# Top-k cross attention: layer norm applied by ScalarE, output rows copied out of PSUM by ScalarE and divided by GpSimd

## The chip, the cores and the metric

The kernel runs on one core of a Trainium2 chip. The metric is the device time of one execution in microseconds (us), as the median of several runs. Below, PE is TensorE's matmul side, DVE is VectorE, ACT is ScalarE, POOL is GpSimd and SP is SyncE.

## What is computed

The program is a stack of transformer layers on `x` of 64 batches, 128 tokens, 128 channels in float32: layer 0 (window attention, top-k cross attention, gated MLP), two more layers with packed attention, and a mixture of experts. The change touches the top-k cross attention of layer 0 alone. Per batch it computes, with 16 heads of 8 channels and 77 context tokens:

```python
h = _ln(x) * (1 + sc_mca) + sh_mca              # layer norm without weights, eps 1e-6, then modulation
q = (h @ w_q + b_q).reshape(B, L, H, D)
k, v = split(ctx @ w_kv + b_kv)                  # 77 keys and values per batch
scores = einsum('bqhd,bkhd->bhqk', q, k) / sqrt(D)
top_s, top_i = top_k(scores, 16)                 # the 16 largest of 77, per head and query
o = einsum('bhqk,bhqkd->bqhd', softmax(top_s), v at top_i)
x = x + (o.reshape(B, L, C) @ w_co + b_co) * g_mca
```

## The kernel before

All engines run their own instruction streams, ordered among each other by semaphores that are written out by hand. `attention_phase` (line 304) builds one attention stage; it is called for the window attention and for the top-k stage (`topk` true), and the same source serves both. The `x` of all batches stays in SBUF (`x_res`).

The top-k stage works in 16 groups of 4 batches. A group has 16 units (`NS`), four per batch; a unit is 4 heads of one batch, 128 queries by 4 x 77 scores. `iterations` (line 414) runs a prologue, groups 0 and 1, a hardware loop of 7 turns with two groups each, groups 14 and 15, and a tail without units; each engine's `body` walks over the units `u` of a group, and work of neighbouring groups is hung onto certain units. For unit `u` the engines do the following.

- PE writes the scores into one of two PSUM banks (`scores`, line 888). For that it waits until ACT has read the unit before the last from the same bank (`s_exp`).
- DVE (`find_top`, line 753) finds the 8 largest per head (MAX8, line 763), does the same on the reduced scores of unit u-1 (line 768), replaces the 8 found in unit u by a very low value in `work` (MATCH_REPLACE8, line 774), and replaces the second 8 of unit u-1 (line 779).
- POOL (line 549) computes the negated scaled maximum of unit u (`scale_maximum`, line 532), which ACT needs as the bias of its exponentials, and then picks for unit u-1 (`pick`): a mask of the replaced entries (line 538) and the product of the exponentials with it (line 542).
- ACT computes four exponentials of unit u, one per head (line 636), once the maximum is there and DVE has made its first replacement. It also copies transposed probabilities (line 622) and outputs (line 629) out of PSUM.
- PE transposes the picked probabilities of unit u-3 (line 927), multiplies those of unit u-4 with the values (line 949; a column of ones in the values gives the sum of the probabilities), and once per batch transposes the output back to rows (`output_to_rows`, line 955) into the PSUM tile `r_ps`.

Once per batch, in units 1, 5, 9 and 13 (`sequence_hooks`, line 433; nine units after the batch's first unit), DVE divides the rows by their sums (`normalise`, line 783): a reciprocal of 16 sums (line 793) and a product over 128 columns (line 804), both read from PSUM. The layer norm of the group after next is spread over a group too. DVE does the statistics in units 1, 2, 3 and 5 (line 702) and the variance in unit 6 (lines 709 and 712), POOL takes the power -0.5 in unit 6 (`rstd_of`, line 526), and DVE applies mean and rstd in units 9, 10, 11 and 15 (`ln_apply`, line 719), one batch each. In unit 14 DVE adds the projected output of the group before to `x` (line 845).

An instruction stream is in order: what stands behind a waiting instruction on an engine waits with it. On POOL the order within a unit is the line quoted here:

```python
scale_maximum(i, u)      # negated maximum of unit u
pick(i, c)               # mask and product of unit c = u - 1
rstd_of(i + 2)           # only in unit 6
```

## Time and profile before

| | |
|---|---|
| Median of three runs | 3758.75 us (3745.01 to 3761.29) |
| Profiled execution | 3756.08 us, its span 3754.3 us |
| Top-k stage | from about 498 us to 1352 us of the span |
| Busy over the span | PE 85%, DVE 74%, ACT 57%, POOL 30% |
| Granted TensorE clock, mean | 0.923 of full speed |

The shares are means over stages with different limits, so the stage itself has to be read: first busy time by engine in a stretch, then who waits for whom, then the timeline. A busy time is counted from an instruction's start to its end; instructions of one engine overlap somewhat, so the distance from start to start is what one costs in a stream. In a group's row the shapes stand as out<-in.

### The profile page before, as it was taken

How to read it: one execution, taken by the hardware profiler on the slowest of the kernel's cores; microseconds unless marked ns; L12 is line 12 of the kernel's file. 1: busy time of each engine (PE TensorE's matmuls, PEld its weight loads, DVE VectorE, ACT ScalarE, POOL GpSimd, SP SyncE). 2: the span in 40 equal slices, each digit the busy share in tenths (PEclk: the TensorE clock that was granted, in tenths of full speed). 3: DMA queues.
4: the chain of work that ended last, by engine and by line, in shares of the span. 5: the costliest groups of instructions: out<-in, count | busy, mean ns of one | idle time of the engine just before them, and what ended most of it. 6: DMA issues, size and time to landing. Idle time of an engine off the chain costs nothing. (4 is left out here: it accounts for less than half of the span.)

```text
span 3754.3 us, 100095 instructions
## 1 busy us (share of the span) xinstructions
PE 3185.2 (85%) x31675; PEld 2000.9 (53%) x31675; DVE 2796.2 (74%) x12629; ACT 2144.8 (57%) x5106; POOL 1143.6 (30%) x1498
## 2 busy tenths in 40 slices
PE   3999967777777779799999988699999988789998
PEld 2454434444444457466666655466666655545555
DVE  5677769999999978488877749588877749663333
ACT  1566645555555557377766646367776656433443
POOL 2000036666666656411122115411121215300000
PEclk9999979889888889699999969799999979999999
DMA  4000000000000000244444410144444410000000
GB/s 126 13 11 11 12 9 9 7 8 8 7 7 7 5 1 0 59 103 107 106 102 102 101 26 1 43 103 106 109 103 100 105 37 1 29 17 10 12 14 14
DMA packets 137521, 164.42 MB, mean 44 GB/s; under 512 B 40982, under 2 KB 87574, under 8 KB 136726
## 3 DMA queue, kind: packets, MB, share of 16 engines
q1 hardware_dynamic: 116342, 124.21, 13.3%
q0 software_dynamic: 12160, 26.04, 2.9%
q10 hardware_dynamic: 8608, 9.18, 1.0%
q8 instruction: 198, 3.24, 0.4%
q14 instruction: 213, 1.74, 0.2%
HBM read 13.87 MB, written 4.19 MB: 5 GB/s over the span
## 5 line engine op out<-in xcount | busy, mean ns | idle before, releaser
L1253 ACT ACTIVATE attn_pT<-attn_t 128x512 f32<-128x512 f32 (+1 forms) x1024 | 555.6, 596 | 333.4 <-PE attn_t L1509 332.9
L1370 DVE TENSOR_REDUCE attn_mx<-attn_s 128x4 f32<-128x512 f32 (+1 forms) x1024 | 548.8, 577 | 148.6 <-PE attn_s L1494 147.9
L636 ACT ACTIVATE topk_prob<-topk_s,topk_nmx 128x77 f32<-128x77 f32 x1024 | 248.3, 326 | 323.6 <-POOL topk_nmx L532 214.4
L1494 PEld LDWEIGHTS attn_s<-packed_keys,packed_queries 32*128 32x128 f32 x4096 | 282.1, 193 | 163.0 <-DVE attn_mx L1370 97.2
L1494 PE MATMUL attn_s<-packed_keys,packed_queries 32*128 32x128 f32 (+1 forms) x4096 | 347.4, 291 | 13.5 <-DVE attn_mx L1370 5.5
L1175 POOL DMA_DIRECT2D packed_queries<-attn_om x256 | 142.5, 557 | 656.7 <-ACT attn_om L1246 652.9
L1534 PE MATMUL attn_o<-attn_pT,attn_vp 128*18 128x128 f32 (+1 forms) x8192 | 337.6, 285 | 0.0
L538 POOL TENSOR_SCALAR topk_mask<-topk_work 128x308 f32<-128x308 f32 x256 | 251.5, 983 | 228.4 <-DVE topk_work L779 228.1
L927 PE MATMUL topk_t<-ident,topk_prob 128*77 128x128 f32 x1024 | 189.3, 315 | 145.3 <-POOL topk_prob L542 144.0
L1509 PE MATMUL attn_t<-packed_queries,packed_keys 32*128 32x128 f32 (+1 forms) x4096 | 306.1, 268 | 0.9 <-ACT attn_pT L1253 0.9
L927 PEld LDWEIGHTS topk_t<-ident,topk_prob 128*77 128x77 f32 x1024 | 135.7, 170 | 262.4 <-ACT topk_pT L622 120.2
L917 PE MATMUL topk_s<-kbd,topk_qT 128*128 128x308 f32 x512 | 215.3, 506 | 52.0 <-ACT topk_prob L636 48.3
L1734 POOL TENSOR_TENSOR mlp_hid<-mlp_hid 128x512 fp32r<-128x512 f32 x160 | 209.9, 1312 | 156.1 <-DVE mlp_hid L1807 107.9
L1509 PEld LDWEIGHTS attn_t<-packed_queries,packed_keys 32*128 32x128 f32 (+1 forms) x4096 | 232.7, 170 | 6.3 <-ACT attn_pT L1253 3.8
L774 DVE MATCH_REPLACE8 topk_work<-topk_top,topk_s 128x77 f32<-128x77 f32 x1024 | 221.1, 227 | 0.0
L1534 PEld LDWEIGHTS attn_o<-attn_pT,attn_vp 128*18 128x18 f32 (+1 forms) x8192 | 185.8, 99 | 65.0 <-issue 46.7
L542 POOL TENSOR_TENSOR topk_prob<-topk_prob,topk_mask 128x308 f32<-128x308 f32 x256 | 213.5, 834 | 21.3
L779 DVE MATCH_REPLACE8 topk_work<-topk_top,topk_work 128x77 f32<-128x77 f32 x1024 | 216.3, 223 | 0.0
L1554 PE MATMUL attn_l<-packed_keys 128*128 128x512 f32 x576 | 207.1, 451 | 0.7 <-DVE attn_vp L1360 0.7
L763 DVE MAX8 topk_top<-topk_s 128x8 f32<-128x77 f32 x1024 | 171.7, 229 | 29.2 <-PE topk_s L917 26.8
L768 DVE MAX8 topk_top<-topk_work 128x8 f32<-128x77 f32 x1024 | 164.4, 222 | 0.0
L622 ACT COPY topk_pT<-topk_t 77x512 f32<-77x512 f32 x256 | 150.3, 587 | 23.0 <-PE topk_t L927 13.5
(289 smaller groups left out, 7465.3 us busy)
## 6 DMA issues: line engine op xcount, KB each, us to landing
packed_queries<-attn_qT SPq DMA_DIRECT2D x720, 64.0 KB, 2.2
packed_keys<-attn_kT SPq DMA_DIRECT2D x384, 64.0 KB, 2.1
packed_queries<-attn_om POOLq DMA_DIRECT2D x256, 64.0 KB, 2.4
packed_queries<-zero_rows SPq DMA_DIRECT2D x120, 128.0 KB, 2.7
packed_keys<-attn_kT SPq DMA_DIRECT2D x384, 39.0 KB, 2.2
kbd<-window_kT SPq DMA_DIRECT2D x512, 8.0 KB
kbd<-topk_kT SPq DMA_DIRECT2D x512, 4.8 KB
weights<-in_weights ACTq DMA_DIRECT2D x1, 3524.5 KB, 14.6
```

Of the source, the lines that this page charges most:

```text
L538: nc.gpsimd.tensor_scalar(mask[:, u % 2, :], work[:, u % 4, :], NEG / 2, None, ALU.is_le).then_inc(s_mask, 1)
L542: nc.gpsimd.tensor_tensor(prob[:, u % 4, :], prob[:, u % 4, :], mask[:, u % 2, :], ALU.mult).then_inc(s_picked, 1)
L636: last = nc.scalar.activation(prob[:, u % 4, h * keys:(h + 1) * keys], s_ps[:, u % 2, h * keys:(h + 1) * keys], ACT.Exp, scale=SCALE, bias ...
L774: last = nc.vector.match_replace(wk_[u % 4][:, h, :], top[:, u % 2, h, :], sc[:, h, :], NEG)
L779: last = nc.vector.match_replace(wk_[c % 4][:, h, :], top2[:, c % 2, h, :], wk_[c % 4][:, h, :], NEG)
L917: last = nc.tensor.matmul(s_ps[:, u % 2, 0:cols], qT[:, par, b * T:(b + 1) * T], r.kbd[:, HU * g:HU * g + HU, b * keys:(b + 1) * keys], st ...
L927: last = nc.tensor.transpose(t_ps[0:rows, c % 2, j * T:(j + 1) * T], prob[:, c % 4, j * rows:(j + 1) * rows], r.ident[:, :])
L1253: nc.scalar.activation(pT[0:keys, c % 2, h, :], t_ps[0:keys, h, :], ACT.Exp, scale=SCALE).then_inc(s_exp, 1)
L1370: nc.vector.tensor_reduce(mx[:, (c // 2) % 2, 2 * k + h, :], sc, AX.X, ALU.max).then_inc(s_max, 1)
L1494: last = nc.tensor.matmul(s_ps[:, h, k * KW:(k + 1) * KW], r.qp[32 * j:32 * j + 32, buf, k, b * T:(b + 1) * T], r.kp[32 * j:32 * j + 32, b ...
L1509: last = nc.tensor.matmul(t_ps[0:keys, h, k * T:(k + 1) * T], r.kp[32 * j:32 * j + 32, buf, k, b * KW:b * KW + keys], r.qp[32 * j:32 * j + ...
L1534: last = nc.tensor.matmul(o_ps[32 * k:32 * k + 18, v * T:(v + 1) * T], vp[0:keys, buf, b, k, v, a, :], pT[0:keys, c % 2, a, k * T:(k + 1) ...
```

## The change

All of it holds for the top-k stage only; the window attention goes on as before.

- The application of the layer norm moves from DVE to ACT, in the same units: `activation(Identity, scale=rstd, bias=-mean*rstd)` for each batch. In the prologue both first groups are applied by ACT, the second behind ACT's copies of the first group's projections.
- The bias for it, `nmr`, is made by POOL in unit 6, behind the power: a product of mean and rstd and a multiplication by -1, four columns each.
- The division moves from DVE to ACT and POOL. ACT copies the sums and outputs of a batch (16 heads x 9 columns) out of PSUM into `orow` (two buffers) in the same units as before. POOL then takes the power -1 of the 16 sums and multiplies; this stands behind `pick` and ahead of the next unit's `scale_maximum`.
- PE waits for ACT's copy instead of the division before it writes the PSUM tile again, and POOL's tail runs over 15 units instead of one, so that the last two batches are divided.

```diff
--- before.py
+++ after.py
@@ -369,6 +369,9 @@
         top2 = sb("top2", [T, 2, HU, 8]) if topk else None
         work = sb("work", [T, 4, cols]) if topk else None
         mask = sb("mask", [T, 2, cols]) if topk else None
+        nmr = sb("nmr", [T, G]) if topk else None
+        orow = sb("orow", [T, 2, H, VM]) if topk else None
+        minus_one = sb("minus_one", [T, H]) if topk else None
         mx = sb("mx", [T, 2, HU])
         nmx = sb("nmx", [T, 2, HU]) if topk else None
         prob = sb("prob", [T, 4, cols])
@@ -392,6 +395,8 @@
         s_top, s_cut, s_top2, s_cut2 = sem("top"), sem("cut"), sem("top2"), sem("cut2")
         s_mask = sem("mask")
 
+        s_nmr, s_rows = sem("nmr"), sem("rows")
+
         s_oT, s_otr, s_rden, s_norm = sem("oT"), sem("otr"), sem("rden"), sem("norm")
 
         s_stats, s_mv, s_var, s_rstd, s_xn = sem("stats"), sem("mv"), sem("var"), sem("rstd"), sem("xn")
@@ -405,7 +410,7 @@
         s_ctx = sem("ctx")
         s_onps, s_onT, s_pjps, s_pg, s_pgps, s_x = sem("onps"), sem("onT"), sem("pjps"), sem("pg"), sem("pgps"), sem("x")
         s_init, s_zero = sem("init"), sem("zero")
-        n_init = 3 if window or KW > keys else 2
+        n_init = 3 if window or topk or KW > keys else 2
         NV = 2 if window else 1
         QB = 16 * (H // 4 + 1 if split else H // 4)
         HB = 16 * (4 if split else H)
@@ -509,6 +514,8 @@
         def _(pool):
             nc.gpsimd.memset(vp[:, :], 0.0).then_inc(s_init, 1)
             pool.wait_ge(s_init, 1)
+            if topk:
+                nc.gpsimd.memset(minus_one[:, :], -1.0).then_inc(s_init, 1)
 
             if window:
                 nc.gpsimd.memset(vp[0:WIN, :, :, :, :, D:D + 1], 1.0).then_inc(s_init, 1)
@@ -523,7 +530,14 @@
 
             def rstd_of(g):
                 pool.wait_ge(s_var, g + 1)
+                if topk:
+                    after(pool, s_xn, g)
                 nc.gpsimd.tensor_tensor(rstd[:, :], vareps[:, :], r.neg_half[:, :], ALU.pow).then_inc(s_rstd, 1)
+                if topk:
+                    pool.wait_ge(s_rstd, g + 1)
+                    nc.gpsimd.tensor_tensor(nmr[:, :], mv[:, :, 0], rstd[:, :], ALU.mult).then_inc(s_nmr, 1)
+                    after_alone(pool, s_nmr, 2 * g + 1)
+                    nc.gpsimd.tensor_scalar(nmr[:, :], nmr[:, :], -1.0, None, ALU.mult).then_inc(s_nmr, 1)
 
             def scale_maximum(i, u):
                 n = NS * i + u
@@ -542,17 +556,32 @@
                 nc.gpsimd.tensor_tensor(prob[:, u % 4, :], prob[:, u % 4, :], mask[:, u % 2, :],
                                         ALU.mult).then_inc(s_picked, 1)
 
+            def divide_rows(i, b):
+                m = G * i + b
+                pool.wait_ge(s_rows, m + 1)
+                if b % G == 0:
+                    after(pool, s_onps, i)
+                nc.gpsimd.tensor_tensor(rden[:, b % 2, :], orow[:, b % 2, :, D], minus_one[:, :], ALU.pow
+                                        ).then_inc(s_rden, 1)
+                pool.wait_ge(s_rden, m + 1)
+                nc.gpsimd.tensor_tensor(on[:, b % G, :].rearrange("p (h d) -> p h d", d=D), orow[:, b % 2, :, 0:D],
+                                        rden[:, b % 2, :].rearrange("p (h a) -> p h a", a=1).broadcast_to([T, H, D]),
+                                        ALU.mult).then_inc(s_norm, 1)
+
             def prologue():
                 rstd_of(0)
                 rstd_of(1)
 
             def body(i, par, first, units, pre, ln):
-                for u in range(NS if units else 1):
+                for u in range(NS if units else PGT + 1):
                     if topk and units:
                         scale_maximum(i, u)
-                    c = lagged(u, 1, first, units)
+                    c = lagged(u, 1, first, units) if units or u == 0 else None
                     if topk and c is not None:
                         pick(i, c)
+                    b = sequence_hooks(u, first, units) if topk else None
+                    if b is not None:
+                        divide_rows(i, b)
                     if ln and u == AGGR:
                         rstd_of(i + 2)
 
@@ -576,6 +605,23 @@
                 if bs[-1] == G - 1:
                     last.then_inc(s_hT, 1)
 
+            def ln_apply(g, bs=range(G)):
+                if bs[0] == 0:
+                    after(act, s_xT, g)
+                    act.wait_ge(s_nmr, 2 * g + 2)
+                for b in bs:
+                    last = nc.scalar.activation(xn[:, b:b + 1, :], r.x[:, bass.ds(G * g + b, 1), :], ACT.Identity,
+                                                scale=rstd[:, b:b + 1], bias=nmr[:, b:b + 1])
+                if bs[-1] == G - 1:
+                    last.then_inc(s_xn, 1)
+
+            def rows_out(i, b):
+                m = G * i + b
+                after(act, s_norm, m - 1)
+                act.wait_ge(s_otr, m + 1)
+                nc.scalar.copy(orow[:, b % 2], r_ps[:, :].rearrange("p (h c) -> p h c", c=32)[:, :, 0:VM]
+                               ).then_inc(s_rows, 1)
+
             def keys_out(g, par):
                 if split:
                     for q in range(4):
@@ -607,10 +653,14 @@
                                      ).then_inc(s_qT, 1)
 
             def prologue():
+                if topk:
+                    ln_apply(0)
                 modulate(0)
                 keys_out(0, 0)
                 queries_out(0, 0)
                 values_out(0, 0)
+                if topk:
+                    ln_apply(1)
 
             def body(i, par, first, units, pre, ln):
                 for u in range(NS if units else PGT + 1):
@@ -654,6 +704,11 @@
                         queries_out(i + 1, 1 - par)
                     if pre and u == VP:
                         values_out(i + 1, 1 - par)
+                    b = sequence_hooks(u, first, units) if topk else None
+                    if b is not None:
+                        rows_out(i, b)
+                    if topk and ln and u in APPLY:
+                        ln_apply(i + 2, [b for b in range(G) if APPLY[b] == u])
                     if not first and u == ONT:
                         after(act, s_pgps, i - 1)
                         act.wait_ge(s_onps, i)
@@ -705,6 +760,8 @@
 
             def ln_variance(g):
                 after_alone(dve, s_stats, g + 1)
+                if topk:
+                    after_alone(dve, s_nmr, 2 * g)
                 for b in range(G):
                     last = nc.vector.bn_aggr(mv[:, b, :], stats[:, b, :])
                 last.then_inc(s_mv, 1)
@@ -809,12 +866,14 @@
             def prologue():
                 ln_stats(0)
                 ln_variance(0)
-                ln_apply(0)
+                if not topk:
+                    ln_apply(0)
                 low_keys(0)
                 low_queries(0)
                 ln_stats(1)
                 ln_variance(1)
-                ln_apply(1)
+                if not topk:
+                    ln_apply(1)
                 for w in range(NV):
                     values_out(0, 0, w)
 
@@ -834,10 +893,10 @@
                         ln_stats(i + 2, [b for b in range(G) if STATS[b] == u])
                     if ln and u == AGGR:
                         ln_variance(i + 2)
-                    if ln and u in APPLY:
+                    if ln and u in APPLY and not topk:
                         ln_apply(i + 2, [b for b in range(G) if APPLY[b] == u])
                     b = sequence_hooks(u, first, units)
-                    if b is not None:
+                    if b is not None and not topk:
                         normalise(i, b)
                     if not first and u == PGT:
                         after_alone(dve, s_pgps, i)
@@ -957,7 +1016,7 @@
                 pe.wait_ge(s_oT, m + 1)
                 if b % G == (1 if window else 2):
                     after(pe, s_x, i if b > 0 else i - 1)
-                after(pe, s_norm, m)
+                after(pe, s_rows if topk else s_norm, m)
                 for g in range(NU):
                     last = nc.tensor.transpose(r_ps[:, g * T:(g + 1) * T], oT[:, b % 2, g * T:(g + 1) * T],
                                                r.ident[:, :])
@@ -1005,7 +1064,8 @@
                         nc.tensor.matmul(l_ps[:, :], r.W(name_o), onT[:, :], start=True, stop=True
                                          ).then_inc(s_pjps, 1)
                     if not first and u == PGT:
-                        after(pe, s_norm, G * i + (1 if window else 2) if units else G * i)
+                        after(pe, s_rows if topk else s_norm,
+                              G * i + (1 if window else 2) if units else G * i)
                         pe.wait_ge(s_pg, i)
                         for b in range(G):
                             last = nc.tensor.transpose(r_ps[:, b * C:(b + 1) * C], pg[:, b * T:(b + 1) * T],
```

## Rows read from the trace of the kernel before

**Rows 1.** Busy time by engine, one turn of the loop (start:end, length, busy with counts).

```profile
core 0: us, PE busy (x) PEld busy (x) DVE busy (x) ACT busy (x) POOL busy (x), PEclk, DMA share, GB/s
725.00:828.00 103.00, 76.15 (x535) 43.33 (x536) 100.51 (x815) 60.07 (x193) 67.35 (x98) 0.88 0.03 7
```

**Rows 2.** Waits of VectorE in the stage: total us, times, longest.

```profile
DVE topk_top L763 <- PE topk_s L917: 26.8, 11, 9.5
DVE topk_rden L793 <- PE topk_r L962: 8.5, 5, 3.5
```

**Rows 3.** Timeline of VectorE: start us, us, engine, line, what, count.

```profile
570.38 0.34 DVE L719 TENSOR_SCALAR topk_xn<-x_res,topk_mv,topk_rstd 128x128 f32<-128x128 f32 x1
570.63 0.67 DVE L763 MAX8 topk_top<-topk_s 128x8 f32<-128x77 f32 x4
...
573.46 0.67 DVE L763 MAX8 topk_top<-topk_s 128x8 f32<-128x77 f32 x4
...
576.28 0.28 DVE L702 BATCH_NORM_STATS2 topk_stats<-x_res 128x6 f32<-128x128 f32 x1
576.48 0.23 DVE L793 RECIPROCAL topk_rden<-topk_r 128x16 f32<-128x16 f32 x1
...
576.96 0.67 DVE L763 MAX8 topk_top<-topk_s 128x8 f32<-128x77 f32 x4
...
592.11 0.37 DVE L709 BATCH_NORM_AGGREGATE topk_mv<-topk_stats 128x2 f32<-128x6 f32 x4
...
592.65 0.67 DVE L763 MAX8 topk_top<-topk_s 128x8 f32<-128x77 f32 x4
...
719.43 0.68 DVE L845 TENSOR_TENSOR x_res<-topk_r,x_res 128x512 f32 x1
...
720.03 0.66 DVE L763 MAX8 topk_top<-topk_s 128x8 f32<-128x77 f32 x4
```

**Rows 4.** Timeline of all engines, one handover; in brackets idle time before and its releaser.

```profile
912.44 0.98 POOL L538 TENSOR_SCALAR topk_mask<-topk_work 128x308 f32<-128x308 f32 x1 [1.47 <-DVE topk_work L779]
912.46 0.67 DVE L763 MAX8 topk_top<-topk_s 128x8 f32<-128x77 f32 x4
...
914.42 0.23 POOL L532 TENSOR_SCALAR topk_nmx<-topk_top 128x4 f32<-128x4 f32 x1
...
914.74 0.97 ACT L636 ACTIVATE topk_prob<-topk_s,topk_nmx 128x77 f32<-128x77 f32 x4 [1.83 <-POOL topk_nmx L532]
...
915.77 0.79 PE L917 MATMUL topk_s<-kbd,topk_qT 128*128 128x308 f32 x2 [0.31 <-ACT topk_prob L636]
```

**Rows 5.** Groups by line in the stage: busy us, mean ns, idle before.

```profile
L542 POOL TENSOR_TENSOR topk_prob<-topk_prob,topk_mask 128x308 f32<-128x308 f32 x256 | 213.5, 834 | 21.3
...
L532 POOL TENSOR_SCALAR topk_nmx<-topk_top 128x4 f32<-128x4 f32 x256 | 58.2, 227 | 46.4 <-DVE topk_top L763 25.7
...
L629 ACT COPY topk_oT<-topk_o 128x512 f32<-128x512 f32 x64 | 38.7, 605 | 0.8 <-PE topk_o L949 0.8
...
L572 ACT ACTIVATE topk_hT<-topk_l,mod 128x128 f32<-128x128 f32 x64 | 26.2, 478 | 9.1 <-PE topk_l L857 9.1
...
L719 DVE TENSOR_SCALAR topk_xn<-x_res,topk_mv,topk_rstd 128x128 f32 (+1 forms) x64 | 21.1, 338 | 2.4 <-POOL topk_rstd L526 2.4
```

**Rows 6.** One line's instructions: count, duration ns min/median/max, first and last start.

```profile
L526 POOL TENSOR_TENSOR topk_rstd<-topk_vareps,neg_half x16: 1006/1035/1037, 500.4 to 1211.8; 128x4 f32<-128x4 f32 x16
...
L1734 POOL TENSOR_TENSOR mlp_hid<-mlp_hid x160: 1265/1296/1523, 1369.2 to 3229.7; 128x512 fp32r<-128x512 f32 x160
```

**Rows 7.** Timeline of VectorE where the loop turns.

```profile
725.16 0.68 DVE L763 MAX8 topk_top<-topk_s 128x8 f32<-128x77 f32 x4 [1.97 <-PE topk_s L917]
```

**Rows 8.** Timeline of VectorE in the tail of the stage.

```profile
1339.32 0.26 DVE L793 RECIPROCAL topk_rden<-topk_r 128x16 f32<-128x16 f32 x1 [3.34 <-PE topk_r L962]
...
1343.39 0.26 DVE L793 RECIPROCAL topk_rden<-topk_r 128x16 f32<-128x16 f32 x1 [3.49 <-PE topk_r L962]
```

**Rows 9.** Timeline of TensorE: a slow pair of score products.

```profile
714.98 1.23 PE L917 MATMUL topk_s<-kbd,topk_qT 128*128 128x308 f32 x2
```

## The prediction

> **What bounds the kernel now.** I first read the busy time by engine in one turn of the stage's loop (two groups of 16 units) [rows 1]: of 103.0 us VectorE (DVE) is busy 100.5, TensorE (PE) 76, GpSimd (POOL) 67, ScalarE (ACT) 60. Then the waits of DVE over the whole stage [rows 2]: 26.8 us in 11 waits, 9.5 of them one wait at the start, so DVE works without a gap and sets the pace. Then DVE's own timeline [rows 3]: from one unit's first MAX8 to the next is 2.83 us in a plain unit (570.63 to 573.46), and each extra step lengthens its unit by its distance from start to start, less than its duration: an application of the layer norm 0.25 (570.38 to 570.63), a division 0.48 (576.48 to 576.96), statistics of one batch 0.20 (576.28 to 576.48), the variance 0.54 (592.11 to 592.65), the residual 0.60 (719.43 to 720.03).
>
> The view that decides the forecast is the handover around POOL [rows 4]. POOL starts the mask of unit u-1 when DVE begins unit u+1 (912.44 against 912.46); call this moment 0. The negated maximum of unit u+1 follows at 1.98, ACT's exponentials at 2.30, PE's scores two units on at 3.33, done at 4.12. They free and fill the score bank that DVE wants at the start of unit u+3, two DVE units after moment 0. So the handover takes 4.16 with 0.04 for the semaphore, DVE's two plain units take 5.64, and POOL may take 1.48 us longer before DVE waits; more if the two units hold extra steps.
>
> **What the change removes.** Of 64 divisions 62 lie inside DVE's stream (the last two in the tail): 62 x 0.49 = 30.4 us (steps of 0.48 to 0.50). Of 64 applications 56 lie in it (groups 0 and 1 run ahead of the loop): 56 x 0.25 = 14.0 us. A few waits of the division for its transposes go too, about 1.6 of the 8.5 us [rows 2]; the 6.8 of the last two, in the tail, remain [rows 8]. Removed: 46 us.
>
> **What it adds on ACT.** An application costs what the same shape with scale and bias costs there, 0.48 us [rows 5], and the copy of 144 columns lies between 0.24 us for 77 columns (four exponentials in 0.97 [rows 4]) and 0.61 us for 512 [rows 5]; I take 0.35. Per loop turn that is 8 x 0.48 + 8 x 0.35 = 6.6 us on 60 of 103 [rows 1]: hidden by ACT's idle time. The copy waits for PE's transposes, and queued behind it are ACT's next PSUM copy and exponentials; but it stands behind the unit's exponentials and is done about 1.0 after moment 0, before POOL's product at 1.9 and ACT's next exponentials at 2.3. The early release of the transposes' PSUM tile is worth nothing where PE is not the bound. I cost ACT at zero; if POOL's cover were gone, unit 9, where copy, application and the activation of line 661 stand behind one another, would show it first, by no more than the copy's 0.35 a group, 6 us in all.
>
> **What it adds on POOL.** Each division becomes a power over 16 columns and a product over 128, placed between the product of unit u-1 and the negated maximum of unit u+1, thus inside the handover. The product: 308 columns take 0.833 and 512 take 1.296 [rows 5, 6], so 2.27 ns a column and 0.134 at no columns; 128 columns make 0.43. The power appears in the trace only with 4 columns, 1.006 us at least and 1.035 at the median [rows 6]. Bounds for 16 columns: nothing per column, 1.04; four whole instructions, 4.14. I take the column view: a 4-column arithmetic instruction takes 0.227 [rows 5], so most of the 1.006 is work on the columns: (1.006 - 0.134) / 4 = 0.218 each over the product's base; 16 columns make 0.134 + 3.49 = 3.6 us. That choice carries the forecast. With two gaps of 0.08 to 0.09 (mask 0.98, product 0.83 and two gaps make the 1.98 of [rows 4]) a division holds POOL for 3.6 + 0.08 + 0.43 + 0.09 = 4.2 us.
>
> The new waits are met long before, as the order of the queues has it: POOL's division waits for the copied rows (about 0.9 early by the estimate above; the negated maximum is queued behind it) and, once per group, for PE's transposes four units back; rstd waits for the application of the group before, the variance on DVE for the negated product of the group before, both many units old. So it is POOL's own time that counts, not a wait.
>
> The Trainium skill (GPSIMD Engine Reference, Elementwise — side-by-side cycle accounting) gives about 2.6 cycles per element for a two-input instruction, at 1.2 GHz; by it (an estimate) 12 more columns add 26 ns, the power stays at 1.06 and the sum is that of the first rival below. The trace agrees with the rule for the product (2.27 ns a column); no run here shows it for a power.
>
> **The stall.** The handover becomes 4.16 + 4.20 = 8.36 after each division. DVE's two units take: behind unit 9 5.64 (stall 2.72), behind 13 with the residual 6.24 (2.12), behind 1 with two statistics 6.04 (2.32), behind 5 with the variance 6.18 (2.18). In unit 6 POOL also computes the group's rstd: power 1.04, new product and negation 0.2 each, gaps: 1.74. It comes while POOL is still late: mask of unit 5 at 6.50, product done 8.38, rstd done 10.12, maximum 10.35, exponentials 11.41, scores 12.26, while DVE, stalled once, is ready at 8.36 + 2.82 = 11.18: another 1.12. After each of these POOL is level with DVE by the next division. Sum: 16 x 2.72 + 16 x 2.12 + 15 x 2.32 + 15 x 2.18 + 13 x 1.12 = 159 us. At each of the 7 turns of the loop DVE already waits about 2.0 [rows 7], right where the stall behind unit 13 falls; I let these overlap: -14. Stalls: 145 us. What is late next is DVE's scores: the wait that is now small [rows 2] becomes the largest.
>
> **Ends.** At the start the chain power, product, negation, application is longer by about 0.6 on POOL and by 4 x (0.48 - 0.34) = 0.6 on ACT [rows 5]: +1. In the tail the last two batches, now 4.1 apart [rows 8], queue on POOL, 4.2 each, and the last one takes 4.2 and a copy where it takes 0.5 now: +4.
>
> Sum against the profiled execution (3756.1 in all, span 3754.3; the median of the three runs lies 2.7 higher, inside the noise of the forecast): 3756 - 46 + 145 + 1 + 4 = **3860 us**.
>
> **Rivals.**
> - *The power costs the same for 16 columns as for 4* (its time is a start-up). A division holds POOL 1.04 + 0.08 + 0.43 + 0.09 = 1.64; stalls are 0.16 behind unit 9 and 0.74 with the rstd: 12 us. 3756 - 46 + 12 + 1 + 1 = **3724**, faster. It decides while the power is below about 1.7 us (0.057 per added column); there the 46 us removed and the stalls balance. For it: no row shows the width's effect, and the other POOL instructions grow by 2.3 to 2.5 ns a column. Against: they don't cost 1.0 us at 4 columns, and a start-up of 0.8 us has no other instance on POOL.
> - *In between*, part start-up, part columns: power 2.3, hold 2.9, stalls 1.42, 0.82, 1.02, 0.88 and 1.12: 79, less 5 at the turns; 3756 - 46 + 74 + 4 = **3788**.
> - *Upper end*: power 4.14 adds 62 x 0.54 = 33, no overlap at the turns 14, and PE's scores more often slow (a pair is seen at 1.23 as well as at 0.79 [rows 4, 9], with a granted clock of 0.88 of the full 2.4 GHz on average [rows 1]; 75 stalls x 0.13) some 10 more: **3917**. This is a width of the forecast, not a case of its own.
>
> **How the numbers follow.** Forecast with its width (3820 to 3917): 0.60. In between: 0.23, of which 0.08 lies within 0.5% (19 us, about what a measurement of this kernel can tell from no change) and 0.15 above. Power without columns: 0.17. So faster 0.17, same 0.08, slower 0.75. The range runs from 3738, which leaves most of the flat case out, to 3905, a little below the sum of all upper terms; the forecast's own range is 3820 to 3905.
>
> **What would show it.** On POOL the power with 128x16 at 3.6 us (1.0 in the first rival), the product at 0.43; on DVE the lines of division and application gone, MAX8 waiting for the scores some 150 us where 27 stood; ACT's exponentials waiting for the negated maximum; POOL's wait for DVE's second replacement, 228 us now, shrunk. The forecast is wrong if the power is cheap, if the handover has more slack than 1.48, or if ACT's copies come late.

## Result and profile after

The changed kernel takes 3862.76 us (median of 4 runs, 3861.32 to 3868.15) where the kernel before takes 3760.02 on the same chip (4 runs, 3745.01 to 3766.77): ratio 1.028, 95% interval 1.0257 to 1.0303. The forecast was 3860. The profiled execution has a span of 3866.0 us against 3754.3, so 111.7 us are to be found.

First the busy time by engine of a long stretch of the stage, before and then after (start:end, length, busy with counts; the number behind PE to POOL is the granted clock).

```profile
600.00:1300.00 700.00, 522.98 (x3627) 294.97 (x3626) 683.03 (x5542) 407.60 (x1311) 459.48 (x670) 0.87 0.03 7
```

```profile
600.00:1300.00 700.00, 500.96 (x3202) 295.35 (x3206) 575.94 (x4749) 384.64 (x1253) 571.49 (x714) 0.77 0.02 7
```

DVE was busy without a gap (98%; [rows 1] is one turn of it) and is now idle for 18% of the time; POOL went from 66% to 82%; no engine is full any more, since POOL too still waits for DVE:

```profile
POOL topk_mask L538 <- DVE topk_work L779: 228.1, 253, 2.0
```

```profile
POOL topk_mask L552 <- DVE topk_work L836: 111.0, 117, 2.0
```

These are waits over the whole stage, before and after (total us, times, longest). The granted clock fell from 0.87 to 0.77.

The groups by line in the stage after the change (busy us, mean ns of one, idle before and its releasers) answer [rows 5, 6]:

```profile
L564 POOL TENSOR_TENSOR topk_rden<-topk_orow,topk_minus_one 128x16 f32<-128x16 f32 x64 | 187.5, 2930 | 2.1 <-ACT topk_orow L622 2.1
...
L686 ACT ACTIVATE topk_prob<-topk_s,topk_nmx 128x77 f32<-128x77 f32 x1024 | 248.6, 328 | 394.1 <-POOL topk_nmx L546 372.9 <-DVE topk_work L831 19.1 <-PE topk_t L986 0.9
...
L613 ACT ACTIVATE topk_xn<-x_res,topk_nmr,topk_rstd 128x128 f32 (+1 forms) x64 | 32.0, 509 | 7.3 <-POOL topk_nmr L540 7.3
...
L622 ACT COPY topk_orow<-topk_r 128x144 f32<-128x144 f32 x64 | 19.2, 300 | 2.4 <-PE topk_r L1021 2.3
```

The power over 16 columns takes 2.93 us, and ACT's exponentials wait 373 us for the negated maximum. DVE's MAX8 then waits for the scores ([rows 2] have 26.8 us in 11 waits; "issue" stands where the profile shows no releaser):

```profile
DVE topk_top L820 <- PE topk_s L976: 172.8, 109, 11.8
DVE topk_top L820 <- issue: 2.5, 1, 2.5
DVE topk_top L820 <- POOL topk_nmx L546: 1.2, 1, 1.2
```

One whole handover, the counterpart of [rows 4], from the timeline of all engines (start us, us, engine, line, what, count, idle before):

```profile
900.38 0.98 POOL L552 TENSOR_SCALAR topk_mask<-topk_work 128x308 f32<-128x308 f32 x1 [1.10 <-DVE topk_work L836]
...
901.44 0.84 POOL L556 TENSOR_TENSOR topk_prob<-topk_prob,topk_mask 128x308 f32<-128x308 f32 x1
...
902.23 2.93 POOL L564 TENSOR_TENSOR topk_rden<-topk_orow,topk_minus_one 128x16 f32<-128x16 f32 x1
...
905.24 0.41 POOL L567 TENSOR_TENSOR topk_on<-topk_orow,topk_rden 128x128 f32<-128x128 f32 x1
...
905.73 0.23 POOL L546 TENSOR_SCALAR topk_nmx<-topk_top 128x4 f32<-128x4 f32 x1
...
906.06 0.97 ACT L686 ACTIVATE topk_prob<-topk_s,topk_nmx 128x77 f32<-128x77 f32 x4 [4.08 <-POOL topk_nmx L546]
...
907.08 1.40 PE L976 MATMUL topk_s<-kbd,topk_qT 128*128 128x308 f32 x2 [2.64 <-ACT topk_prob L686]
...
908.58 0.68 DVE L820 MAX8 topk_top<-topk_s 128x8 f32<-128x77 f32 x4 [2.15 <-PE topk_s L976]
```

It lasts 908.58 - 900.38 = 8.20 us. [Rows 4] give 4.16 without the division; the division holds POOL 3.37 longer (the negated maximum stands 905.73 - 900.38 = 5.35 behind the mask, 1.98 before), and the score pair took 1.40 instead of 0.79: 4.16 + 3.37 + 0.61 = 8.14, and 0.06 more lies between the pair's end and the MAX8. The windows around that pair show why it was slow (clock behind the five busy times):

```profile
902.20:904.50 2.30, 2.02 (x14) 0.85 (x14) 2.30 (x20) 0.00 (x0) 2.30 (x2) 1.00 0.01 4
904.50:907.00 2.50, 0.00 (x0) 0.00 (x0) 1.93 (x18) 0.94 (x5) 2.26 (x4) 0.84 0.00 0
907.05:908.50 1.45, 1.42 (x4) 0.93 (x5) 0.00 (x0) 0.97 (x3) 1.23 (x3) 0.50 0.00 0
```

PE ran at 1.00 (2.4 GHz), had nothing to do from 904.5 to 907 because the stall holds it too, and came back at 0.50 (1.2 GHz) with the very product that DVE was waiting for. It is not so after every stall. Behind unit 5's division PE is idle as long, but the pair that ends the wait still runs at 0.80 to 1.00 in most groups and takes 0.76 to 0.91 us:

```profile
833.70 0.79 PE L976 MATMUL topk_s<-kbd,topk_qT 128*128 128x308 f32 x2 [2.66 <-ACT topk_prob L686]
```

Over the stage 71 of the 106 waits for scores above 0.3 us stand behind a slow pair (over 1.1 us).

Where the 111.7 us come from: waits for scores +147.5 between the first MAX8 and the end of the units (172.8 + 2.5 + 1.2 after; 26.8 + 2.2 of the same kinds before), the wait of the last residual in the tail 19.9 where 7.0 stood (+12.9), the division's own waits gone (-8.5 [rows 2]), and DVE work gone: the time from the first MAX8 to the start of the last residual went from 837.6 to 946.9 us, which leaves 147.5 + 12.9 - 8.5 - 109.3 = 42.6 for it. The other 2.4 lie outside this stretch.

### The profile page after: what moved, and what is told of

Its sections match the earlier page's. It is cut to its first block and busy times, and to the rows that moved or that the text cites. A ratio compares the mean times of both kernels' runs of the same rounds, so it can differ in the third digit from the quotient of the medians.

```text
span 3866.0 us, 100350 instructions
## 1 busy us (share of the span) xinstructions
PE 3236.9 (84%) x31675; PEld 2047.3 (53%) x31675; DVE 2758.4 (71%) x12437; ACT 2179.6 (56%) x5234; POOL 1362.0 (35%) x1659
## 5 line engine op out<-in xcount | busy, mean ns | idle before, releaser
L976 PE MATMUL topk_s<-kbd,topk_qT 128*128 128x308 f32 x512 | 256.9, 592 | 209.7 <-ACT topk_prob L686 207.1
L820 DVE MAX8 topk_top<-topk_s 128x8 f32<-128x77 f32 x1024 | 172.5, 230 | 177.2 <-PE topk_s L976 172.8
L986 PE MATMUL topk_t<-ident,topk_prob 128*77 128x128 f32 x1024 | 212.1, 345 | 47.2 <-POOL topk_prob L556 46.0
L986 PEld LDWEIGHTS topk_t<-ident,topk_prob 128*77 128x77 f32 x1024 | 171.3, 195 | 149.1 <-ACT topk_pT L672 86.5
L976 PEld LDWEIGHTS topk_s<-kbd,topk_qT 128*128 128x128 f32 x512 | 100.2, 244 | 272.3 <-ACT topk_prob L686 233.5
L564 POOL TENSOR_TENSOR topk_rden<-topk_orow,topk_minus_one 128x16 f32<-128x16 f32 x64 | 187.5, 2930 | 2.1 <-ACT topk_orow L622 2.1
```

What stands on the lines that cost most here:

```text
L976: last = nc.tensor.matmul(s_ps[:, u % 2, 0:cols], qT[:, par, b * T:(b + 1) * T], r.kbd[:, HU * g:HU * g + HU, b * keys:(b + 1) * keys], st ...
L986: last = nc.tensor.transpose(t_ps[0:rows, c % 2, j * T:(j + 1) * T], prob[:, c % 4, j * rows:(j + 1) * rows], r.ident[:, :])
```

## Experiments

All expectations were written before the runs; "the kernel before" ran beside each. The runs were made on several chips, on which the kernel before took 3750.5 to 3760.6 us; each ratio is against the kernel before on the same chip. In what follows a score pair is the two score products of a unit, and it is called slow above 1.1 us.

**The two halves of the change, each alone.** First the layer norm alone: the division stays on DVE (only `divide_rows`, `rows_out` and PE's waits for them are taken back).

```diff
+++ only the layer norm moved, against after
...
-                    if b is not None:
-                        divide_rows(i, b)
...
-                    if b is not None:
-                        rows_out(i, b)
...
-                    if b is not None and not topk:
+                    if b is not None:
                         normalise(i, b)
```

> Only the layer norm moves to ScalarE; VectorE divides as before. Theory A: 56 applications of 0.25 us leave VectorE (-14), GpSimd's rstd step of 1.74 us in unit 6 exceeds the slack of 1.48 by 0.26 in 13 groups (+3), start +1: about 3748 against 3760, a gain of 0.3%. Theory B: ScalarE's applications stand ahead of its exponentials and cost more than they free: at or above the kernel before, 3760 to 3790.

Measured 3753.68 us, ratio 0.9991 (0.9975 to 1.0008): no change clear of the noise, where 0.3% was expected. DVE's waits for scores are 38.9 us in 24 where 26.8 in 11 stood, 12 us more. Some 4 of these lie in the first group, some 3 at the turns of the loop (2 of them a wait that the profile before puts under "issue"), and the rest are short waits elsewhere: 14 above 0.3 us where 4 stood, each behind a slow pair, 1.27 us on average. This fits POOL steps in unit 6 that use up the slack when PE is at the lower clock; no run tests it by itself.

Then the division alone: applications on DVE as before, no `nmr`.

```diff
+++ only the division moved, against after
-                if topk:
-                    ln_apply(0)
...
-                    if topk and ln and u in APPLY:
-                        ln_apply(i + 2, [b for b in range(G) if APPLY[b] == u])
...
-                    if ln and u in APPLY and not topk:
+                    if ln and u in APPLY:
```

> Only the division moves; the layer norm is applied by VectorE as before. Theory A: the stalls behind the divisions remain, the units 10 and 11 are 0.25 us longer and cover that much of the stall behind unit 9, and the rstd step is 0.7 shorter: about 3859, within 10 us of the changed kernel. Theory B (ScalarE's queue): without the applications ScalarE's exponentials come earlier, the time falls below 3840.

Measured 3853.32 us, ratio 1.0257 (1.0225 to 1.0289), waits for scores 136.5 us in 107. So the division carries the loss, and the two halves add up: -4 and +96 us beside +103 for both, the remainder being no larger than the intervals.

**How long the power is.** The same kernel with the power over 4 or 8 of the 16 sums (the other heads are left undivided), and with the power done twice (the second result unused).

```diff
+++ power over 4 columns, against after (8 columns: 0:8)
-                nc.gpsimd.tensor_tensor(rden[:, b % 2, :], orow[:, b % 2, :, D], minus_one[:, :], ALU.pow
+                nc.gpsimd.tensor_tensor(rden[:, b % 2, 0:4], orow[:, b % 2, 0:4, D], minus_one[:, 0:4], ALU.pow
```

> The changed kernel, but GpSimd's power takes 4 of the 16 sums of a batch; the other 12 reciprocals stay at 1, so 12 of 16 heads are left undivided. Everything else stays: copy, waits, product, order. Theory A (the time the power holds GpSimd inside the handover sets the stall): the power falls from 2.93 to about 1.03 us, a division holds 1.5 instead of 3.4, the stalls behind the divisions nearly vanish, and the time falls to that of the first rival, about 3725 (3715 to 3745), 0.9% under the kernel before. Theory B (the row copies and applications on ScalarE and the new waits make the exponentials late): the power matters little, the time stays above 3830.

> The changed kernel with GpSimd's power taken of 8 of the 16 sums (the other 8 reciprocals stay at 1, so half of the heads are left undivided). With 1.037 us for 4 columns and 2.93 for 16 the power should take 0.40 + 8 x 0.158 = 1.67 us. Theory A with the measured slope between 4 and 16 columns, (3863 - 3752) / 1.89 = 59 us of time per us of power: 3752 + 0.63 x 59 = 3789 (3780 to 3800). By the prediction's own first rival, break-even at a power of 1.7 us, it would be 3757.

```diff
+++ power twice, against after
+                nc.gpsimd.tensor_tensor(spare[:, b % 2, :], orow[:, b % 2, :, D], minus_one[:, :], ALU.pow
+                                        ).then_inc(s_spare, 1)
                 nc.gpsimd.tensor_tensor(rden[:, b % 2, :], orow[:, b % 2, :, D], minus_one[:, :], ALU.pow
```

> The changed kernel with GpSimd's power of 16 columns done twice in a row. Theory A: every division holds GpSimd 3.0 us longer inside the handover, all slack is used up already, so 62 x 3.0 = 186 more: about 4049 (4030 to 4070). Theory B (order and waits, not the hold): less than half of that, below 3950.

| power per division | measured us | ratio (95%) | waits for scores in the stage |
|---|---|---|---|
| 1.04 (4 columns) | 3751.94 | 0.999 (0.997 to 1.001) | 69.0 in 57 |
| 1.67 (8 columns) | 3783.84 | 1.0054 (1.003 to 1.0078) | 86.7 in 79 |
| 2.93 (16 columns) | 3862.76 | 1.028 (1.0257 to 1.0303) | 172.8 in 109 |
| 5.83 (twice 16) | 4044.11 | 1.0767 (1.0732 to 1.0802) | 351.4 in 107 |

The durations are the groups of POOL by line in each kernel (busy us, mean ns):

```profile
L565 POOL TENSOR_TENSOR topk_rden<-topk_orow,topk_minus_one 128x4 f32<-128x4 f32 x64 | 66.3, 1037 | 4.0 <-ACT topk_orow L623 4.0
```

```profile
L565 POOL TENSOR_TENSOR topk_rden<-topk_orow,topk_minus_one 128x8 f32<-128x8 f32 x64 | 106.5, 1665 | 3.4 <-ACT topk_orow L623 3.4
```

Three widths lie on one line: (1665 - 1037) / 4 = 157 ns and (2930 - 1665) / 8 = 158 ns a column, with 0.41 us at no columns. The time follows. Against the kernel before on the same chip the four kernels stand at -5.7, +23.2, +102.7 and +293.6 us: from 1.67 to 2.93 that is 79.5 / 1.265 = 63 us for each us of power, and from 2.93 to 5.83 190.9 / 2.90 = 66. There are 62 divisions in DVE's stream: from 1.67 up each us on POOL comes back as about a us on DVE, one for one. From 1.04 to 1.67 it is 28.9 / 0.628 = 46 us per us, so at 1.04 some of the divisions are still hidden. Between the two shorter ones the line crosses the time before at about 1.2 us.

The 8-column and the doubled power came out as expected (3784 for 3789, 4044 for 4049). The 4-column kernel missed its expectation by 27 us. Its timeline shows what the sum lacked; in unit 6 POOL's steps and then a slow pair,

```profile
904.65 1.04 POOL L536 TENSOR_TENSOR topk_rstd<-topk_vareps,neg_half 128x4 f32<-128x4 f32 x1
...
905.77 0.20 POOL L539 TENSOR_TENSOR topk_nmr<-topk_mv,topk_rstd 128x4 f32<-128x4 f32 x1
...
906.13 0.23 POOL L541 TENSOR_SCALAR topk_nmr<-topk_nmr 128x4 f32<-128x4 f32 x1 [0.16 <-POOL topk_nmr L539]
...
907.79 1.39 PE L977 MATMUL topk_s<-kbd,topk_qT 128*128 128x308 f32 x2 [1.98 <-ACT topk_prob L687]
...
909.28 0.68 DVE L821 MAX8 topk_top<-topk_s 128x8 f32<-128x77 f32 x4 [1.15 <-PE topk_s L977]
```

and three units later scores that start late because PE, at the lower clock, still has other products of that unit ahead of them:

```profile
911.42 1.06 PE L1022 MATMUL topk_r<-ident,topk_oT 128*128 128x128 f32 x4
912.27 1.05 PE L977 MATMUL topk_s<-kbd,topk_qT 128*128 128x308 f32 x2
...
913.43 0.69 DVE L821 MAX8 topk_top<-topk_s 128x8 f32<-128x77 f32 x4 [1.23 <-PE topk_s L977]
```

Of its 52 waits for scores above 0.3 us 39 stand behind a slow pair.

**What the clock adds.** PE is given extra work whose result is the same (the transposes of the picked probabilities are repeated): in one run twice in every unit, in another four times, but only in those units where PE waits anyway.

```diff
+++ transposes twice in every unit, against after
-                for j in range(4):
-                    last = nc.tensor.transpose(t_ps[0:rows, c % 2, j * T:(j + 1) * T],
-                                               prob[:, c % 4, j * rows:(j + 1) * rows], r.ident[:, :])
+                for k in range(2 if topk else 1):
+                    for j in range(4):
+                        last = nc.tensor.transpose(t_ps[0:rows, c % 2, j * T:(j + 1) * T],
+                                                   prob[:, c % 4, j * rows:(j + 1) * rows], r.ident[:, :])
```

> The changed kernel, with the transposes of the probabilities done twice on TensorE (same data into the same place), 0.43 us more of matmuls a unit at full speed, off the handover. The changed kernel has a granted clock of 0.76 to 0.79 in the stage and 105 of 252 recorded pairs of score products are slow (over 1.1 us), before 0.87 and 39. Theory A (the lower clock that comes with an idler TensorE makes the handover longer, so part of the loss is its): the granted clock rises, slow pairs become fewer, and the time falls by 10 to 35 us, to 3828 to 3853. Theory C (the slow pairs cost nothing, GpSimd alone counts): the time stays at 3863 or rises.

```diff
+++ transposes four times where PE waits, against after (the rest as above)
+                for k in range(4 if topk and c >= 0 and c % 4 == 0 else 1):
```

> The changed kernel, with the transposes of the probabilities done four times (same data, same place) in units 3, 7, 11 and 15 alone, where TensorE waits 2.6 to 3.5 us for ScalarE anyway; the units in which TensorE has other work are left alone, unlike in the run that doubled all of them. Theory A (slow pairs of score products lengthen the handover): the granted clock rises from 0.77, slow pairs fall from 105 of 252, the waits behind the divisions fall by 0.3 to 0.6 us each, the time by 15 to 35 us, to 3828 to 3848. Theory C (the clock costs nothing there): 3858 or more.

In every unit: 3866.91 us, ratio 1.0305 (1.027 to 1.034), no gain where 10 to 35 us were expected. The clock of the stretch rose to 0.89 and the slow pairs fell from 108 to 55 of all 256 (the expectations count 105 of 252), but waits grew where the extra work stood ahead of the scores (in unit 1 of a group 1.4 us where 0.56 stood); the waits in total stayed (174.1). That run alone decides nothing. Only in the gaps: 3843.82 us, ratio 1.0212 (1.018 to 1.0245), 19 us better than the change. The windows and the waits of DVE:

```profile
600.00:1300.00 700.00, 549.46 (x3848) 342.66 (x3848) 586.60 (x4829) 395.40 (x1279) 583.63 (x727) 0.87 0.03 7
```

```profile
DVE topk_top L820 <- PE topk_s L976: 147.0, 116, 11.8
...
DVE topk_top L820 <- POOL topk_nmx L546: 9.8, 5, 2.0
```

The pair ahead of a wait takes 0.98 us on average (107 waits above 0.3 us, 46 slow) where it takes 1.15 in the change (106 waits, 71 slow): 0.17 x 106 = 18 us, by this estimate nearly all of the 19. More work on PE makes this kernel faster, which shows that the lower clock is a part of the loss. How large the whole part is stays open, since 46 pairs are still slow; 83 us of the loss remain in this run.

**Is it the place on POOL?** The same division, but behind the next unit's negated maximum instead of ahead of it.

```diff
+++ division behind the negated maximum, against after
                     if topk and units:
                         scale_maximum(i, u)
+                    b = sequence_hooks(u - 1, first, units) if topk and units and u > 0 else None
+                    if b is not None:
+                        divide_rows(i, b)
...
-                    b = sequence_hooks(u, first, units) if topk else None
+                    b = sequence_hooks(u, first, units) if topk and not units else None
```

> The changed kernel with the same work, but GpSimd's division stands behind the next unit's negated maximum instead of ahead of it. Theory A (the place inside the handover counts): the 0.6 to 1.3 us for which GpSimd waits there for VectorE are used, what is left of the hold makes GpSimd late for the maximum after that: each stall shrinks by 0.6 to 1.0, the time falls by 40 to 60 us to about 3815. Theory D (GpSimd's total load counts): the load is the same, the time stays within 10 us of 3863.

Measured 3861.12 us, ratio 1.0287 (1.0253 to 1.0322): the place is worth nothing, and the 3815 of theory A was wrong by 46 us. The timeline of POOL and DVE after such a division:

```profile
869.88 2.94 POOL L564 TENSOR_TENSOR topk_rden<-topk_orow,topk_minus_one 128x16 f32<-128x16 f32 x1
...
875.38 0.23 POOL L546 TENSOR_SCALAR topk_nmx<-topk_top 128x4 f32<-128x4 f32 x1
...
877.67 0.23 POOL L546 TENSOR_SCALAR topk_nmx<-topk_top 128x4 f32<-128x4 f32 x1
...
878.53 0.68 DVE L823 MAX8 topk_top<-topk_s 128x8 f32<-128x77 f32 x4 [1.49 <-PE topk_s L979]
...
883.04 0.68 DVE L823 MAX8 topk_top<-topk_s 128x8 f32<-128x77 f32 x4 [1.40 <-PE topk_s L979]
```

One stall becomes two shorter ones, 9 to 10 us a group in all, about as in the change. POOL, running without a gap, does a unit in 877.67 - 875.38 = 2.29 us where DVE takes 2.83 [rows 3], so it makes up 0.54 in each unit; a division of 3.37 needs six units, and the next one comes after four. POOL stays late for several units wherever the division stands, and it catches up only because DVE is held.

Theory D, the total load of POOL, has the right time here, but the load by itself does not make the loss. Without a gap POOL would need 16 x 2.29 + 4 x 3.4 + 1.8 = 52 us a group, about what a group takes in the kernel before (50 to 54), while the change takes 58. POOL waits 111 us for DVE over the stage, in the lines above, and DVE waits 173 us for the scores: the two wait for each other by turns. What is shown is that the length of the division counts; that it has to stand ahead of the negated maximum to cost this much is not.

**A cheaper division.** The reciprocal goes back to DVE (0.25 us from PSUM), and POOL keeps only the product over 128 columns; the layer norm stays on ACT.

```diff
+++ reciprocal on VectorE, against after
-                nc.gpsimd.tensor_tensor(rden[:, b % 2, :], orow[:, b % 2, :, D], minus_one[:, :], ALU.pow
-                                        ).then_inc(s_rden, 1)
...
-                act.wait_ge(s_otr, m + 1)
+                act.wait_ge(s_rden, m + 1)
...
+                    if b is not None and topk:
+                        m = G * i + b
+                        after(dve, s_norm, m - 1)
+                        dve.wait_ge(s_otr, m + 1)
+                        nc.vector.reciprocal(rden[:, b % 2, :],
+                                             r_ps[:, :].rearrange("p (h c) -> p h c", c=32)[:, :, D]
+                                             ).then_inc(s_rden, 1)
...
```

> The changed kernel with the reciprocal of the sums back on VectorE (read from PSUM), so that GpSimd has only the product; ScalarE's copy waits for the reciprocal because both read the same PSUM tile. Theory A: GpSimd is held 0.5 us a division, less than the slack of 1.48, so no stall behind divisions; VectorE loses 14 us of applications and 62 x 0.21 = 13 of products, and pays 3 with rstd and 3 at the ends: about 3735, 0.6% faster than the kernel before. Theory B: copy and waits remain, and with them most of the loss: above 3830.

Measured 3732.88 us, ratio 0.9938 (0.9909 to 0.9968): as expected, 0.6% faster than the kernel before, and the fastest kernel of the study. Its waits:

```profile
DVE topk_top L818 <- PE topk_s L981: 45.6, 37, 11.8
...
DVE topk_rden L903 <- PE topk_r L1028: 10.8, 12, 3.4
```

The same with POOL's product and the two steps for `nmr` put behind the next unit's negated maximum:

```diff
+++ product and nmr later, against the kernel above
+                    if topk and ln and u == AGGR + 1:
+                        bias_of(i + 2)
+                    b = sequence_hooks(u - 1, first, units) if topk and units and u > 0 else None
+                    if b is not None:
+                        divide_rows(i, b)
```

> As the version with the reciprocal on VectorE, but GpSimd's product moves behind the next unit's negated maximum, where GpSimd waits for VectorE anyway, and so do the two steps that make the bias of the layer norm (unit 7). Theory A: what is inside the handover is what it was before the change, VectorE's waits for the scores fall from 46 us to about 28, the time to about 3718, 1.1% under the kernel before. If GpSimd's total load counted and not the place, the time would stay at 3733.

Measured 3739.97 us, ratio 0.9967 (0.9947 to 0.9988): not to be told from the run above, and 22 us over its expectation, so here too the place is worth nothing that shows. The waits for scores fell to 38.4 in 24, those of the reciprocal for PE's transposes rose to 14.8 in 15. Of the groups inside the loop that do not end at a turn, two at a granted clock of 0.93 to 0.96 take 47.5 and 48.6 us, three at 0.78 to 0.81 take 49.6; of those that end at a turn, two at 0.95 to 0.97 take 50.1 and 51.0, two at 0.79 to 0.81 take 53.5 and 53.7. This suggests that PE at the lower clock is the next limit once POOL is out of the way; no run tests it.

## Why the prediction was right, point by point

- **What bounds the kernel and the mechanism: right in the main.** DVE sets the pace before; POOL's division makes the scores late; the wait for scores becomes the largest. The slope of 63 to 66 us per us of power, with 62 divisions, shows that the length of POOL's hold, and not the number of instructions moved, sets the time. The prediction laid the cost on the division's place ahead of the negated maximum. The run with the division behind it costs the same, so that detail is not borne out.
- **Removed, 46 us: right,** 42.6 of DVE's work and 1.7 of the division's waits in the stream (8.5 less the 6.8 in the tail).
- **The power, 3.6 us: mis-sized.** It takes 2.93. The step that was off is the base: the prediction gave the power the product's 0.134 us at no columns and put all the rest on the four columns, 0.218 each. It is 0.41 and 0.158. The hold is 3.37, not 4.20.
- **The handover, 4.16 with a score pair of 0.79: mis-sized the other way.** A stall leaves PE idle, and the pair that ends it mostly runs at half the clock, 1.40. The prediction had this effect as 10 us in the upper end only. With the right power the prediction's own formula gives stalls of 1.49 behind unit 1, 1.35 behind unit 5, 1.12 for the rstd, 1.89 behind unit 9 and 1.29 behind unit 13, 7.14 us a group and 108 over the stage. Less 9 at the turns the total is about 3814. The slow pairs are worth an estimated (1.15 - 0.79) x 106 = 38 us of the 49 that are missing to 3863. The other 11 are not assigned by any run. So the two errors cancel, and that is luck: the sum was right to 3 us, its terms only to some 45.
- **The stalls, 10.46 us a group: right as a sum,** 10.3 found, because the handover with its division came to 8.2 where 8.36 was forecast. One group of the timeline of DVE has

```profile
821.10 0.68 DVE L820 MAX8 topk_top<-topk_s 128x8 f32<-128x77 f32 x4 [2.08 <-PE topk_s L976]
...
834.59 0.68 DVE L820 MAX8 topk_top<-topk_s 128x8 f32<-128x77 f32 x4 [1.27 <-PE topk_s L976]
...
839.14 0.68 DVE L820 MAX8 topk_top<-topk_s 128x8 f32<-128x77 f32 x4 [1.65 <-PE topk_s L976]
...
842.54 0.69 DVE L820 MAX8 topk_top<-topk_s 128x8 f32<-128x77 f32 x4 [0.49 <-PE topk_s L976]
...
850.42 0.68 DVE L820 MAX8 topk_top<-topk_s 128x8 f32<-128x77 f32 x4 [2.14 <-PE topk_s L976]
...
864.51 0.68 DVE L820 MAX8 topk_top<-topk_s 128x8 f32<-128x77 f32 x4 [2.13 <-PE topk_s L976]
...
867.98 0.68 DVE L820 MAX8 topk_top<-topk_s 128x8 f32<-128x77 f32 x4 [0.56 <-PE topk_s L976]
```

  that is 2.08 behind unit 1 (forecast 2.32), 1.27 + 1.65 + 0.49 = 3.41 behind unit 5 and the rstd (3.30), 2.14 behind unit 9 (2.72); behind 13 it is 2.13 + 0.56 = 2.69 at the start of the next group (2.12). The overlap at the loop's turn held: the wait there is 2.1 to 2.5 us where it is mostly 2.13 in groups without a turn. Only the count was off. The loop makes 6 turns, not 7 (`Fori(1, NG // 2 - 1)`, groups 2 to 13), and before the change DVE waits about 2.0 us at 5 places, where groups 4, 6, 8, 10 and 12 begin, so 10 us overlap and not 14.
- **ACT at nothing: right.** Its copy takes 0.30 (0.35 forecast), the application 0.51 (0.48), and POOL's power waited 2.1 us for the copy in 64 times.
- **Ends, +1 and +4: near.** The first MAX8 comes 0.2 us later (513.55 after 513.36). The tail's last residual waits 19.9 where 7.0 and, for the last two divisions, 6.8 stood: +6.1.
- **The first rival and its break-even at 1.7 us: wrong.** The kernel with the 1.04 us power, which is that rival's case, gives 3752 and not 3724, and the 1.67 us power is already slower than before. The prediction took the slack of 1.48 at its full size. In these two cases 28 and 33 us are missing (its formula gives 3751 for 1.67 us). The lines of the 4-column kernel above show two causes, slow pairs and PE's other products ahead of the scores; how the 28 us divide between them is not measured. The forecast had a chance of 0.17 on "faster" for a case that would have been no change.

The Trainium skill (GPSIMD Engine Reference, Elementwise — side-by-side cycle accounting) has about 2.6 cycles per element for a two-input instruction, at 1.2 GHz an estimated 2.2 ns. For the mask's product and the rows' product the rows here agree (835 ns at 308 columns and 406 at 128, 2.4 ns a column); for the power they don't, 158 ns a column.

## What to carry to other kernels

Ask for every instruction that is moved to a less busy engine where in that engine's order it lands and whose handover it lengthens: here 46 us of work taken off the bound engine cost 147 us of waiting, because 3.4 us on an engine at 65% stood between a result and the consumer two units on. Moving them to a later place on that engine gained nothing, because the engine made up only 0.54 us a unit. Price the instruction at its real size before moving it; a reciprocal of 0.25 us on VectorE became a power of 2.93 us on GpSimd, and moving everything but that one instruction gave the fastest kernel. And when a stall is worked out, let it slow TensorE too: the product that ends the stall can run at the lower clock, as here ahead of 71 of the 106 longer waits.

## What the runs showed of the hardware

A power on GpSimd costs 0.41 us and 0.158 us a column (1.037, 1.665 and 2.930 us at 4, 8 and 16 columns of 128 partitions), some 66 times a product's column. TensorE's granted clock in the stage went from 0.87 to 0.77 when its work per time fell (523 us of 700 busy before, 501 after), and back to 0.87 when useless transposes filled its gaps; with them the kernel was 19 us faster than without.
